# Spectral loop with a fifth building bank, moved transforms, and filters loaded first

**Profile.** The page is one execution under the profiler, slowest core; times in us unless marked ns, Lnnn a source line. Parts: engine busy times, 40 slices in busy tenths (PEclk is TensorE's granted clock), DMA queues, the critical chain, the costliest instruction groups (busy, mean ns, idle before and its releaser), DMA issues. The chain is left out here.

```text
span 2819.3 us, 93457 instructions
## 1 busy us (share of the span) xinstructions
PE 2444.5 (87%) x37584; PEld 1494.6 (53%) x37584; DVE 1796.7 (64%) x5508; ACT 1662.5 (59%) x3262; POOL 400.9 (14%) x394
## 2 busy tenths in 40 slices
PE   4889898998559999999927969999999999999955
PEld 3666666666423333333312247777777777777721
DVE  3666666666468888888612447677677677677622
ACT  3777777777456666666611346666666666666610
POOL 4122221220001212222220001001001001001000
PEclk8999999999879999999965979999999999999966
DMA  5323222222201111111155833333333333333379
GB/s 107 97 79 87 76 81 72 67 71 67 76 15 38 53 60 60 60 38 60 45 121 167 239 94 94 99 94 94 98 95 94 97 96 94 98 95 94 86 214 305
DMA packets 349358, 266.41 MB, mean 94 GB/s; under 512 B 102897, under 2 KB 312434, under 8 KB 347314
## 3 DMA queue, kind: packets, MB, share of 16 engines
q1 hardware_dynamic: 337362, 235.46, 29.9%
q0 software_dynamic: 2880, 16.78, 2.3%
q10 hardware_dynamic: 8704, 8.39, 1.0%
HBM read 147.50 MB, written 113.11 MB: 92 GB/s over the span
## 5 line engine op out<-in xcount | busy, mean ns | idle before, releaser
L1516 DVE COPY wf<-ps_w 128x512 f32<-128x512 f32 x1024 | 659.4, 686 | 278.8 <-PE ps_w L1410 278.8
L1480 ACT COPY wf<-ps_w 128x512 f32<-128x512 f32 x1024 | 579.1, 591 | 383.5 <-PE ps_w L1407 382.7
L1427 PE MATMUL ps_y<-wf,u_w 128*32 128x128 f32 x16384 | 554.0, 276 | 0.1
L697 PE MATMUL ps_f<-h_sb,w2t 128*128 128x512 f32 x1024 | 513.0, 621 | 20.0 <-ACT h_sb L763 20.0
L1427 PEld LDWEIGHTS ps_y<-wf,u_w 128*32 128x32 f32 x16384 | 417.6, 110 | 54.1 <-issue 1.2
L1407 PE MATMUL ps_w<-v_w,mst 54*128 54x128 bf16 x4096 | 357.7, 219 | 37.7 <-DVE wf L1516 26.7
L763 ACT ACTIVATE h_sb<-ps_h 128x512 f32<-128x512 f32 x512 | 278.7, 594 | 157.4 <-PE ps_h L690 157.3
L1410 PE MATMUL ps_w<-v_w,mst 51*128 51x128 bf16 x4096 | 360.8, 220 | 0.0
L1407 PEld LDWEIGHTS ps_w<-v_w,mst 54*128 54x128 bf16 x4096 | 233.2, 94 | 201.0 <-issue 107.7
L407 ACT ACTIVATE a_prob<-a_neg,a_nmax 128x308 f32<-128x308 f32 x512 | 285.4, 558 | 63.3 <-DVE a_nmax L460 63.1
L401 ACT COPY a_prob_t<-a_ps_t 128x384 f32<-128x384 f32 x512 | 241.4, 472 | 95.5 <-PE a_ps_t L325 95.5
(11 more groups left out here) (206 smaller groups left out, 3007.4 us busy)
## 6 DMA issues: line engine op xcount, KB each, us to landing
prod_d<-y_sb SPq DMA_DIRECT2D x128, 256.0 KB, 2.2
sig_d<-spec SPq DMA_DIRECT2D x16, 1024.0 KB, 9.7
a_sig<-sig_d SPq DMA_DIRECT2D x64, 256.0 KB, 3.2
y_t<-prod_d SPq DMA_DIRECT2D x256, 64.0 KB, 2.4
inv_d<-g_sb SPq DMA_DIRECT2D x128, 128.0 KB, 2.4
g_in<-inv_d SPq DMA_DIRECT2D x16, 1024.0 KB, 8.6
a_v_win<-v_d SPq DMA_DIRECT2D x256, 55.0 KB
a_x_tok<-in_x POOLq DMA_DIRECT2D x32, 256.0 KB, 3.8
```

The costliest lines, as they stand in the source:

```text
L697: pe.matmul(ps_o[h][:, :], w2t[:, c, :], h_sb[u % 4][:, :], start=(c == 0), stop=(c == CHUNKS - 1)).then_inc(h_used, 1)
L1427: mm = pe.matmul(ps_y[q][32 * j:32 * j + 32, (s % 4) * 128:(s % 4 + 1) * 128], by, wf[u % 2][:, col:col + 2, :], start=(c == 0), stop=(c = ...
L1480: nc.scalar.copy(wf[u % 2][:, 0:128, EG * g:EG * g + EG], ps_w[2 * (n % 2)][:, :].rearrange("p (e c) -> p c e", e=EG)).then_inc(p_copied, 1)
L1516: dve.tensor_copy(wf[u % 2][:, 128:256, EG * g:EG * g + EG], ps_w[2 * (n % 2) + 1][:, :].rearrange("p (e c) -> p c e", e=EG)).then_inc(q_c ...
```

**Timings so far.**

| what | value |
|---|---|
| median of three runs | 2822.65 us (2813.72 to 2825.22) |
| profiled execution | 2821.08 us, span 2819.3 us |
| TensorE busy over the span | 2444.5 us (87%) |
| VectorE, ScalarE, GpSimd busy | 1796.7, 1662.5, 400.9 us |
| attention and token stages | up to 1443 us |
| preparation | 1443 to 1642 us |
| spectral loop | 1642 to about 2700 us |
| TensorE busy, 2000 to 2200 us | 193.06 us at granted clock 1.00 |
| TensorE busy, 1480 to 1500 us | 19.30 us at granted clock 0.50 |

**Reference program.**

```python
def _stu_conv(phi, u, n):                  # phi (L, 16), u (b, sl, 128), n = 8192
    Vf = jnp.fft.rfft(phi, n=n, axis=0)
    Uf_p = jnp.fft.rfft(u, n=n, axis=1)
    Uf_m = jnp.fft.rfft(u * sgn3, n=n, axis=1)
    U_plus = jnp.fft.irfft(Vf[None, :, :, None] * Uf_p[:, :, None, :], n=n, axis=1)[:, :sl]
    U_minus = jnp.fft.irfft(Vf[None, :, :, None] * Uf_m[:, :, None, :], n=n, axis=1)[:, :sl]
    U_minus = U_minus * sgn[None, :, None, None]
    return (U_plus, U_minus)
def _compute_spectral(u, sigma, phi, Mpp, Mpm):
    U_plus, U_minus = _stu_conv(phi, u, PADDED_SL)
    s = sigma ** SIGMA_POW
    out = jnp.einsum('btkd,k,kde->bte', U_plus, s, Mpp)
    out = out + jnp.einsum('btkd,k,kde->bte', U_minus, s, Mpm)
    return out
def _stu(u, sigma, phi, Mu, Mpp, Mpm):
    return _compute_spectral(u, sigma, phi, Mpp, Mpm) + _compute_ar_u(Mu, u)
...
t = t + _L1_ffn_ref(_ln_t(t), ...)         # the chosen candidate's _stu, added to t
```

**Patch.** In the loop, `ps_w` has five banks used in turn instead of four, and `ps_v` becomes a part of `ps_ug`, with waits to match. The inverse stands in round 1 instead of 2, the signal transform in 3 instead of 5, the filters in 5 instead of 4; the evictions move with them. The third spectrum copy (a negated one) goes from VectorE to GpSimd. In the preparation the filter inputs come before the first signal load, the spectra use the slots of `spec` turned by two, so that the wait for the stored filters stands at step 8 instead of 0, and the second signal load waits for the stored filters.

```diff
--- before.py
+++ after.py
@@ -1118,7 +1118,7 @@
                     n0, b0 = QN * (q % 4), 2 * (q // 4)
                     for c in range(2):
                         sp.dma_start(sig_d[:, c * R + n0:c * R + n0 + QN, b0 * D:(b0 + 2) * D],
-                                     spec[c * R:(c + 1) * R, q % 4, :].rearrange("p (n d) -> p n d", d=2 * D)).then_inc(s_ust[q % 4], 16)
+                                     spec[c * R:(c + 1) * R, (q + 2) % 4, :].rearrange("p (n d) -> p n d", d=2 * D)).then_inc(s_ust[q % 4], 16)
                 sp.wait_ge(s_ast, 32)
                 for q in range(4):
                     sp.wait_ge(s_ust[q], 64)
@@ -1131,13 +1131,13 @@
                         pool.dma_start(u_in[R * r:R * r + R, i, :], u_d[2 * i + r].rearrange("(a n) d -> a (n d)", a=R)).then_inc(s_u[i], 16)
 
                 pool.memset(u_in[0:R, 1, 0:R * ROWS], 0.0).then_inc(s_clear, 1)
+                pool.wait_ge(s_phi, 32)
                 load_u(0)
-                pool.wait_ge(s_phi, 32)
                 raw = f_raw[:, :].rearrange("p (n k) -> p n k", k=NF)
                 for r in range(3):
                     pool.tensor_copy(f_in[:, 0::2, NF * r:NF * r + NF], raw[:, 0::2, :]).then_inc(s_rows, 1)
                     pool.tensor_copy(f_in[:, 1::2, ODD + NF * r:ODD + NF * r + NF], raw[:, 1::2, :]).then_inc(s_rows, 1)
-                pool.wait_ge(s_amm, len(fsteps))
+                pool.wait_ge(s_ast, 32)
                 load_u(1)
 
             @block.tensor
@@ -1190,11 +1190,11 @@
                     nc.scalar.copy(m_hi[0:ROWS, n % 2, :].rearrange("p (e d) -> p e d", d=4),
                                    ps_m[n % 4][0:ROWS, :].rearrange("p (d e) -> p e d", e=D)).then_inc(s_mhi, 1)
                     act.wait_ge(s_umm, 2 * n + 1)
-                    if n == 0:
+                    if n == 8:
                         act.wait_ge(s_ast, 32)
                     if n >= 16 and n % 4 == 0:
                         act.wait_ge(s_ust[n // 4 % 4], 32)
-                    nc.scalar.copy(spec[:, n // 4 % 4, :].rearrange("p (n b d) -> p n b d", b=2, d=D)[:, 4 * (n % 4):4 * (n % 4) + 4, 0, :],
+                    nc.scalar.copy(spec[:, (n // 4 + 2) % 4, :].rearrange("p (n b d) -> p n b d", b=2, d=D)[:, 4 * (n % 4):4 * (n % 4) + 4, 0, :],
                                    ps_a[2 * (n % 2)][:, :].rearrange("p (n d) -> p n d", d=D)).then_inc(s_uact, 1)
 
             @block.vector
@@ -1250,11 +1250,11 @@
                                              in0=m_hi[0:ROWS, n % 2, :].rearrange("p (e d) -> p e d", d=4), scalar=lo_of_m[0:ROWS, :],
                                              in1=ps_m[n % 4][0:ROWS, :].rearrange("p (d e) -> p e d", e=D), op0=ALU.mult, op1=ALU.add).then_inc(s_mst, 1)
                     dve.wait_ge(s_umm, 2 * n + 2)
-                    if n == 0:
+                    if n == 8:
                         dve.wait_ge(s_ast, 32)
                     if n >= 16 and n % 4 == 0:
                         dve.wait_ge(s_ust[n // 4 % 4], 32)
-                    dve.tensor_copy(spec[:, n // 4 % 4, :].rearrange("p (n b d) -> p n b d", b=2, d=D)[:, 4 * (n % 4):4 * (n % 4) + 4, 1, :],
+                    dve.tensor_copy(spec[:, (n // 4 + 2) % 4, :].rearrange("p (n b d) -> p n b d", b=2, d=D)[:, 4 * (n % 4):4 * (n % 4) + 4, 1, :],
                                     ps_a[2 * (n % 2) + 1][:, :].rearrange("p (n d) -> p n d", d=D)).then_inc(s_udve, 1)
 
 
@@ -1279,15 +1279,18 @@
             y_sb = two(sb, "y_sb", [128, 512])
             y_t = [sb(f"y_t{i}", [128, CH]) for i in range(3)]
             g_sb = two(sb, "g_sb", [128, CH])
-            ps_w = [ctx.enter_context(nc.psum_tensor(f"ps_w{i}", [128, 512], F32)) for i in range(4)]
+            ps_w = [ctx.enter_context(nc.psum_tensor(f"ps_w{i}", [128, 512], F32)) for i in range(5)]
             ps_y = [ctx.enter_context(nc.psum_tensor(f"ps_y{i}", [128, 512], F32)) for i in range(2)]
             ps_ug = ctx.enter_context(nc.psum_tensor("ps_ug", [128, 512], F32))
-            ps_v = ctx.enter_context(nc.psum_tensor("ps_v", [128, 128], F32))
+            ps_v = ps_ug[:, 0:128]
+
+            def bank(n, odd):
+                return ps_w[(2 * n + odd) % 5]
 
             sig_in, fil_in, ib_in = two(sem, "sig_in"), two(sem, "fil_in"), two(sem, "ib_in")
             fb_in = [sem(f"fb_in{i}") for i in range(3)]
             v_ready, u_ready = sem("v_ready"), sem("u_ready")
-            vhi_done, v_done, u_put, u_done = sem("vhi_done"), sem("v_done"), sem("u_put"), sem("u_done")
+            vhi_done, v_done, u_put, u_signed, u_done = sem("vhi_done"), sem("v_done"), sem("u_put"), sem("u_signed"), sem("u_done")
             p_ready, q_ready = sem("p_ready"), sem("q_ready")
             p_copied, q_copied = sem("p_copied"), sem("q_copied")
             y_ready, y_copied = sem("y_ready"), sem("y_copied")
@@ -1379,6 +1382,8 @@
                     pe.wait_ge(fb_in[k % 3], 16 * (k // 3) + 16)
                     if k >= 1:
                         pe.wait_ge(v_done, k)
+                    if k >= 2:
+                        pe.wait_ge(u_put, 2 * k)
                     pe.matmul(ps_v[0:ROWS, (k % 2) * R:(k % 2) * R + R], a_fil[k % 2][:, :],
                               fb[k % 3][:, :].rearrange("p (c k) -> p c k", c=2)[:, :, 0:KAPPA], start=True, stop=True).then_inc(v_ready, 1)
 
@@ -1386,9 +1391,10 @@
                     pe.wait_ge(sig_in[k % 2], 16 * (k // 2) + 16)
                     pe.wait_ge(fb_in[k % 3], 16 * (k // 3) + 16)
                     if k >= 1:
-                        pe.wait_ge(u_put, 3 * k)
+                        pe.wait_ge(u_put, 2 * k)
                     if k >= 4:
                         pe.wait_ge(g_done, k - 3)
+                    pe.wait_ge(v_done, max(min(k + 1, NK1), 2))
                     for b in range(NB):
                         mm = pe.matmul(ps_ug[:, b * 128:(b + 1) * 128], a_sig[k % 2][:, b * D:(b + 1) * D], fb[k % 3][:, :], start=True, stop=True)
                     mm.then_inc(u_ready, 1)
@@ -1400,8 +1406,9 @@
                         pe.wait_ge(v_done, 2 * (u // 2) + 2)
                     if n >= 2:
                         pe.wait_ge(p_copied, n - 1)
-                        pe.wait_ge(q_copied, n - 1)
-                    to_p, to_q = ps_w[2 * (n % 2)], ps_w[2 * (n % 2) + 1]
+                    if n >= 3:
+                        pe.wait_ge(q_copied, n - 2)
+                    to_p, to_q = bank(n, 0), bank(n, 1)
                     for i in range(EG):
                         e = EH * (u % 2) + EG * g + i
                         mp = pe.matmul(to_p[:, i * 128:(i + 1) * 128], mst[0:EVEN_ROWS, e, :], v[0:EVEN_ROWS, :], start=True, stop=True)
@@ -1433,7 +1440,8 @@
                     for h in range(2):
                         pe.wait_ge(y_in[h][m % 3], 32 * (m // 3) + 32)
                     pe.wait_ge(ib_in[m % 2], 16 * (m // 2) + 16)
-                    pe.wait_ge(u_put, 3 * min(m + 4, NK1))
+                    pe.wait_ge(u_put, 2 * min(m + 4, NK1))
+                    pe.wait_ge(v_done, min(m + 5, NK1))
                     pe.matmul(ps_ug[:, :], ib[m % 2][:, :], y_t[m % 3][:, :], start=True, stop=True).then_inc(inv_ready, 1)
 
                 filters(0)
@@ -1441,14 +1449,14 @@
                 transform(0)
                 for u in range(UNITS + 3):
                     for r in range(ROUNDS):
-                        if r == 2 and u >= 3:
+                        if r == 1 and u >= 3:
                             if u - 3 >= 1:
                                 pe.wait_ge(g_done, u - 3)
                             invert(u - 3)
-                        if r == 4 and u + 2 < NK1:
+                        if r == 3 and u + 1 < NK1:
+                            transform(u + 1)
+                        if r == 5 and u + 2 < NK1:
                             filters(u + 2)
-                        if r == 5 and u + 1 < NK1:
-                            transform(u + 1)
                         if u < UNITS:
                             for g in (2 * r, 2 * r + 1):
                                 build(u, g)
@@ -1478,7 +1486,7 @@
                     n = GROUPS * u + g
                     act.wait_ge(p_ready, n + 1)
                     nc.scalar.copy(wf[u % 2][:, 0:128, EG * g:EG * g + EG],
-                                   ps_w[2 * (n % 2)][:, :].rearrange("p (e c) -> p c e", e=EG)).then_inc(p_copied, 1)
+                                   bank(n, 0)[:, :].rearrange("p (e c) -> p c e", e=EG)).then_inc(p_copied, 1)
 
                 filters(0)
                 filters(1)
@@ -1488,11 +1496,11 @@
                             even(u, g)
                         if g == 0 and 0 <= u - 2 < UNITS:
                             products(u - 2, 1)
-                        if g == 4 and u >= 3:
+                        if g == 2 and u >= 3:
                             inverse(u - 3)
                         if g == 8 and 0 <= u - 1 < UNITS:
                             products(u - 1, 0)
```

(18 more changed lines are left out.)

**Effect.** The edit saved 2.6% of the run time.

The changed kernel took 2746.23 us (median of four runs, 2742.80 to 2754.91) against 2821.11 us before, a ratio of 0.9742 with a 95% interval of 0.9710 to 0.9774. The profiled execution has a span of 2741.8 us, 77.5 us less than before.

| stretch | before, us | after, us | less |
|---|---|---|---|
| up to the preparation | 1443.3 | 1442.8 | 0.5 |
| preparation | 198.8 | 186.5 | 12.3 |
| loop, up to the first apply | 23.5 | 22.1 | 1.4 |
| loop, first to last apply | 1030.1 | 974.2 | 55.9 |
| loop, drain | 14.7 | 15.1 | -0.4 |

What follows compares the result with a forecast made beforehand. The prediction took TensorE, 96.6% busy at full clock, to bound the spectral loop, and the preparation to be serial. Its sum was 2822 - 58 + 5 - 15 - 17 = 2737 us, range 2708 to 2768 us.

Steps and rivals of the forecast that it cites:

- 58 us: Spectral loop: fewer TensorE waits for VectorE and ScalarE evictions take 0.9 us from each of 64 units.
- the feared wait: Loop, shared bank: TensorE waits for VectorE's backlog every unit, 134 us against 90 gained, about 2866 us; slower 0.01.
- Covering ScalarE's waits: Loop: two of ScalarE's three extra copies fall before an inverse or the filters; one wait of about 0.26 us stays.
- The earlier inverse: Loop: inverse 1.57 us earlier, its input needing two transfers in a row; up to 0.2 us a unit, 5 us counted.
- Filters first: Preparation: filter copies no longer wait 20.16 us behind 4 MB of signal loads; 15 us less.
- writing first to the two slots that hold no filters removes both: 17 us: Preparation: removes TensorE's 11.37 us wait for stored filters and the 6 us lost at half clock.
- in the preparation everything is serial: Preparation: basis for expecting 15 us from loading filters earlier and 17 us from removing TensorE's wait and half clock.

**Why the prediction was right in the loop and wrong on a step of the preparation.**

**The total held; a term of it did not.** The forecast was 2737 us with 2708 to 2768 us; it took 2746.23 us. The loop was to give 58 us less 5 us for a late inverse, and gave 55.9 us. The preparation was to give 32 us and gave 12.3 us in the traces. 7.8 us of the traces' difference came from the last block, whose code is unchanged and whose time varies from 101.0 to 108.1 us over the changed kernels run, so it belongs to neither. That was luck: it made up for part of what the preparation fell short, and without it the time would be about 2754 us, still inside the range.

**The main cause: TensorE no longer waits for VectorE's late evictions.** Before, VectorE did three spectrum copies (0.42 us each) at the end of every unit, and then had four evictions in arrears, 2.57 us; with four banks TensorE could be only one group ahead and lost some 0.73 us in two rounds. Two waits of 0.26 us for ScalarE came on top, of which one is left. Over a unit the waits fell from about 1.25 to 0.3 us, and the unit from 16.27 to 15.33 us. Two runs bracket the fifth bank. With only the bank left of the loop's change (old rounds for transform and inverse, three copies on VectorE; filters one round earlier than before), VectorE was in arrears by the same four evictions, yet the loop took 980.6 us, 49.5 us less than the 1030.1 us before. With everything but the bank it took 993.3 us against 974.2 us, so the rest of the loop's change (the copies in mid unit, one of them on GpSimd, and the places that cover ScalarE's waits) reaches 36.8 us by itself. The parts overlap, and their sum is not the gain. The copy on GpSimd was worth 9.7 us beside the bank and the old rounds, where the same loop code differs by up to 4.7 us between traces. The Trainium skill, page "PSUM — Partial Sum Buffer", section "Specifications (TRN2)", has 8 banks a partition, each of 512 fp32 values. The tiles of the profile (128x512) fit that, and it is why the filters' small tile had to share a bank with the transform for a fifth building bank; no run here shows the limit itself.

**The bank shared by transform, inverse and filters: the feared wait did not come.** The way to a slower kernel was to be 2.1 us a unit of waits for VectorE at that bank. In the changed kernel the weight loads of the transform stood 0.20 us a unit, no more than after any apply.

**Covering ScalarE's waits: right.** The prediction said that two of ScalarE's three extra copies would be hidden behind an inverse or the filters on TensorE, and one wait of 0.26 us would stay. The unit after has exactly one, at the round after the inverse. A share of the gain of the run with only the bank is of this kind too, as its filters stand in the round after the inverse: 0.26 us a unit, some 16 us over 63 units. So the bank's own part of its 49.5 us is nearer 33 us. The kernel with everything but the bank has this cover too, so its copies' own part of 36.8 us is nearer 20 us, and of the 55.9 us of both together some 40 us were VectorE's. That split is an estimate worked out from the timelines and wasn't run by itself.

**The earlier inverse: right, small.** It was to cost 5 us, and its matmul waited 6.0 us between 1700 and 2600 us. With the inverse put back to round 2, and transform and copies to the end of the unit, it never waited and the loop took 970.9 us, 3.3 us less. That is within the spread of the same loop code (974.1 to 978.8 us in four kernels), so with five banks in place, moving the inverse and the transform gave nothing.

**Filters first: right.** The step was to save 15 us. GpSimd waited 3.99 us for the filter inputs instead of 20.16 us, and the first filter matmul came 16.1 us earlier in the stage.

**The step that failed: "writing first to the two slots that hold no filters removes both: 17 us".** "Both" are TensorE's wait of 11.37 us for the stored filters and the half clock behind it. The wait was removed, and step 8 of the 32 waited 13.51 us for its weights instead, with some 20 us at half clock after it (granted clock 0.50, 1.2 GHz, from 1531 to 1551 us) where before there were about 15. The preparation gave 12.3 us in all and filters first 16.1 us of it, so in place of 17 us gained this step lost about 4 us. The prediction said "in the preparation everything is serial" and took it for a chain of waits of TensorE. Its other bound, the transfers, was near: the DMA engines were busy 0.77 of its 192 us before (from 1450 us), which is 148 us, and two stretches had the most room. The windows of the kernel before (duration; busy time and count of TensorE, its weight loads, VectorE, ScalarE and GpSimd; granted clock, share of the DMA engines, GB/s):

```profile
1480.00:1500.00 20.00, 19.30 (x24) 7.37 (x23) 4.66 (x10) 4.07 (x9) 0.40 (x1) 0.50 0.14 31
1500.00:1525.00 25.00, 12.24 (x20) 3.04 (x20) 4.32 (x21) 2.07 (x3) 0.63 (x2) 0.64 0.98 309
1525.00:1535.00 10.00, 5.68 (x8) 1.45 (x8) 3.30 (x5) 2.64 (x5) 0.00 (x0) 0.50 0.06 24
```

The removed wait lay in the second line: 25 us at 309 GB/s are 7.7 MB, the filters' store and the second signal load side by side. The windows of the changed kernel:

```profile
1480.00:1500.00 20.00, 13.60 (x24) 3.96 (x23) 7.56 (x28) 5.04 (x10) 0.00 (x0) 0.60 0.91 193
...
1515.00:1530.00 15.00, 2.65 (x8) 0.57 (x6) 1.80 (x3) 1.29 (x3) 0.00 (x0) 0.67 0.99 210
```

Filters first used up the first stretch (0.14 to 0.91). From there on, at the full clock, four steps take 12.6 us and bring 1.1 MB of weights and 2.1 MB of stores, about 258 GB/s. Where the stage runs steadily (1550 to 1590 us of the kernel with the signal load issued 18 us earlier) the engines indeed moved 256 to 276 GB/s at shares of 0.93 to 0.99. That leaves hardly any room for the second signal load of 4 MB; before, it went out while TensorE stood still. The wait that was removed had been hiding it. One run shows it. With the load held back until the third chunk of weights had landed, that chunk came in under 8 us, but the fourth then took 24 us and step 12 waited 12.73 us; the preparation was 185.6 us against 186.5 us. A second run fits but proves less. With the load issued 18 us earlier, while the filters' store was going out, a wait of 6.0 us stood at step 8 still and the preparation took 176.1 us; but kernels whose preparation was the changed one waited 6.8 to 13.5 us there and took 180.5 to 186.5 us, so how much the place of the load is worth stays open. The Trainium skill, page "DMA: Bandwidth & Descriptors", section "Issuing engines are not separate DMA queues", says that DMAs started by different engines run on the same 16 DMA engines and interleave. The trace agrees: a chunk issued by SyncE took 24 us instead of 8 us beside the load that GpSimd had issued.

What stays open: the runs place the wait with the transfers and the signal load, but none shows the bound of the stage with all waits gone, and how much of the 17.19 us that SyncE spent on issuing one store of spectra is cause rather than effect wasn't tried. Nor is it known why the same preparation ran at half clock behind its wait for 8 us in one kernel and for 19 to 20 us in others.

**What to carry to other kernels.**

A removed wait is worth its length only if nothing else used it: ask which transfers ran while the engine stood still, add them to what the next steps move, and compare with the rate at which the DMA engines were already full (here 258 GB/s wanted of 256 to 276). When an evicting engine has a burst of other work, one more buffer and moving the burst each remove a good part of the same wait (49.5 us and 36.8 us, 55.9 us together, about 16 us of each from covered ScalarE waits), so try the cheaper one first and don't add the two. Once-a-unit work on the bound engine can cover a wait if it stands right behind the round in which an evicting engine has extra work: one such place saved 0.26 us a unit.

**What the runs showed of the hardware.**

- The issue of a DMA can itself take long while another engine's large load is in flight: a store of spectra usually needed 0.6 to 0.7 us of SyncE, also where the DMA engines were at a share of 0.91 to 1.01 (1570 to 1590 us), but 17.19 us at 1506.79 us with GpSimd's 4 MB signal load in flight, and the next chunk of weights could be issued only at 1524.03 us.
- The same code differs by several microseconds between traces in the stages that lean on transfers: the last block took 101.0 to 108.1 us, and the unedited changed preparation 180.5 to 186.5 us with a wait of 6.8 to 13.5 us at step 8, while a unit of the TensorE-bound loop repeats to 0.1 us.
- A wait of TensorE costs more than its length when the clock falls with it: a step of the preparation takes 3.15 us at granted clock 1.00 and 5.97 us at 0.50, and the half clock lasted 8 to 20 us behind waits of 6.8 to 13.5 us, not in their order (19 us behind 6.8 us, 8 us behind 12.5 us).
